# A spectral network with attention behind it: scale, shift and Gelu before the transposition, and a dense layer as four row tiles

## The chip, the cores and the metric

The kernel runs on one core of a Trainium2 chip, as one program. Its time is the device time in microseconds (us), given as the median of three runs; a profiled execution, taken apart from them, gives the span and all rows shown here.

## The reference, cut to what matters

128 images of 64 x 64 pixels with 3 channels pass a network with 32 channels, then an attention layer and a product-key layer work on its output. The change touches the network only:

```
h = layer_norm(x @ fc0_w + fc0_b, ln0_g, ln0_b)
for i in range(4):
    x1 = spectral_conv(h, w1, w2)                  # 12 x 24 frequencies kept, complex channel mixing
    x2 = einsum('bchw,oc->bohw', h, conv_w[i]) + conv_b[i]
    h = layer_norm(x1 + x2, ln_g[i], ln_b[i])      # over the 32 channels of a pixel
    if i < 3: h = gelu(h)
h = gelu(h @ fc1_w + fc1_b)                        # 32 -> 128
h = gelu(h @ fc2_w + fc2_b)                        # 128 -> 64
h = h @ fc3_w + fc3_b                              # 64 -> 1
```

All of it is float32.

## The kernel before, in words

`build` strings the stages together: `forward_pass` for layer -1 (the first pass), then for each of four layers `mix_pass` (the channel mixing of the kept frequencies) and a pass over all pixels: `forward_pass` for layers 0 to 2 (the middle passes) and `final_pass` for layer 3 (the last). Attention and the product-key layer follow. Stages are separated by a barrier of all engines, and each has its own buffers.

A pass goes over 32 quads of four images. A quad's 4 x 32 channels fill the 128 partitions, and its 4096 pixels are 32 tiles of 128, taken as 8 groups of four tiles, so that a group is 128 x 512 numbers, one PSUM bank. The order of work is written out by hand: each engine runs `body(q)` with eight slots, and in slot s it does its part for group s of the quad and for earlier groups by fixed lags (`q.back(s, lag)`). Engines meet by semaphores alone, and each takes its own instructions strictly in order. Where several waits stand before one instruction, all must hold.

A group in a middle pass goes this way. TensorE (`accumulate`, L504 and L508) adds up the inverse transform (for two groups at once, in even slots) and the 1x1 convolution; its output has pixels on the partitions and 16 blocks of 32 channels along the row. There are four such banks (`acc`), and a bank is written again only when `normalise` of its old group is done: an even group waits for the group three before it. ScalarE squares it (`squares`, L388), VectorE sums the squares over each pixel's channels (`sums`, L349), GpSimd adds epsilon (L315) and raises to the power -0.5 (L317; both are `root`), and VectorE multiplies the bank in PSUM by that (`normalise`, L356). TensorE transposes four tiles (`to_channels`, L518), which puts channels on the partitions; there ScalarE applies gain, shift and Gelu in one activation with per-partition scale and bias (`affine`, L400) and writes the result `hout`, which is stored for the next layer. TensorE transposes the same four tiles back (`to_pixels`, L527), VectorE copies them to `hb` (`copy_hb`, L366), and from there `forward` takes the row and column transforms (L547 to L576), whose PSUM banks `fp` are emptied by ScalarE and VectorE half and half (`evacuate`, L249). In the same slots the inverse transform of the next quad is prepared (`prepare`, L481 and L485, copied out by `z_copy`), in the same PSUM bank `turnp` that `to_channels` uses.

The SP queue loads constants, then for each quad the previous layer's h and the mixed spectrum, two quads ahead at most. ScalarE's queue issues the stores of h (in slot 3) and of the spectrum (slot 1). GpSimd's does roots only.

In the last pass VectorE first copies the accumulated bank to `raw` in SBUF (`copy_acc`, L751), normalises from there (L729, lag 1, right behind the root), and after `to_channels` applies gain and shift (`affine`, L758). The first dense layer contracts over 32 channels, so each of the four images is a matmul on a row tile of 32 partitions (`fc1`, L901). It is done as two pairs, each pair into the two banks `fc1p`, each emptied by one Gelu over 1024 columns (`gelu1`, L802). The second dense layer (`fc2`, L910) fills one of two banks for each pair by two column tiles of 64; a Gelu each (`gelu2`, L809). The third (`fc3`, L920), for two groups at once, has a bank of its own, and VectorE adds its bias (`finish`, L775).

Of the kernel before, what the change touches and what calls it, by code (L numbers as in the profile page):

```python
# [23 lines left out]
QI = 4  # L24
# [566 lines left out]

def final_pass(nc, layer, T):

    ZU = 7
    with ExitStack() as ctx:
# [23 lines left out]
        g1 = m.sb("g1", [128, 2, 2, 512])  # L619
# [45 lines left out]
        with nc.Block() as blk:  # L665
# [47 lines left out]
            def _(dve):  # L713
# [39 lines left out]
                def affine(q, g):  # L753
                    if q.exists:
                        n = unit(q, g)
                        wait(dve, ta_made, n + 1)
                        wait(dve, fc1_made, (n - 1) * 2)
                        dve.tensor_scalar(hln[:, g % 2, :], turnp[:, :], gain[:, 0:1], shift[:, 0:1], ALU.mult, ALU.add).then_inc(ln_made, 1)  # L758
# [9 lines left out]
                def finish(q, g):  # L768

                    if q.exists and g % 2 == 1:  # L770
                        pair = unit(q, g) // 2
                        wait(dve, fc3_made, pair + 1)
                        if g == 1:
                            wait(dve, out_stored[q.parity], q.uses(2) * 64)
                        dve.tensor_scalar(o1[:, q.parity, g // 2, :], fc3p[:, :], b3[:, 0:1], None, ALU.add).then_inc(out_biased, 1)  # L775
# [13 lines left out]
            def _(act):  # L789
# [7 lines left out]
                def gelu1(q, g, pair):  # L797
                    if q.exists:
                        n = unit(q, g) * 2 + pair
                        wait(act, fc1_made, n + 1)  # L800
                        wait(act, fc2_made, n - 1)
                        act.activation(g1[:, pair, :, :], fc1p[:, :, :], ACT.Gelu, bias=b1[:, 0:1]).then_inc(fc1_gelu, 1)  # L802

                def gelu2(q, g, pair):
                    if q.exists:
                        n = unit(q, g)
                        wait(act, fc2_made, n * 2 + pair + 1)
                        wait(act, fc3_made, n // 2 - 1)
                        act.activation(g2[:, (n // 2) % 2, 2 * (g % 2) + pair, :], fc2p[pair][:, :], ACT.Gelu, bias=b2[:, 0:1]).then_inc(fc2_gelu, 1)  # L809
# [28 lines left out]
            def _(pe):  # L838
# [55 lines left out]
                def fc1(q, g, pair):  # L894
                    if q.exists:
                        n = unit(q, g) * 2 + pair
                        wait(pe, ln_made, unit(q, g) + 1)
                        wait(pe, fc1_gelu, n)
                        for e in range(2):
                            i = 2 * pair + e  # L900
                            mm = pe.matmul(fc1p[:, e, :], w1[C * i:C * i + C, :], hln[C * i:C * i + C, g % 2, :], start=True, stop=True)  # L901
                        mm.then_inc(fc1_made, 1)

                def fc2(q, g, pair):
                    if q.exists:
                        n = unit(q, g) * 2 + pair
                        wait(pe, fc1_gelu, n + 1)
                        wait(pe, fc2_gelu, n - 1)
                        for e in range(2):
                            mm = pe.matmul(fc2p[pair][64 * e:64 * e + 64, :], w2[:, :], g1[:, pair, e, :], start=True, stop=True)  # L910
                        mm.then_inc(fc2_made, 1)

                def fc3(q, g):

                    if q.exists and g % 2 == 1:
                        pair = unit(q, g) // 2
                        wait(pe, fc2_gelu, pair * 4 + 4)
                        wait(pe, out_biased, pair)
                        for c in range(4):
                            mm = pe.matmul(fc3p[32 * c:32 * c + 32, :], w3[:, :], g2[:, pair % 2, c, :], start=True, stop=True)  # L920
                        mm.then_inc(fc3_made, 1)

                def body(q):
                    for s in range(GROUPS):
                        at = q + 1
                        fc1(*q.back(s, 3), 0)
                        inverse_rows(q, s)
                        prepare(at, s, q.n * GROUPS + s - 2)
                        convolve(q, s)
                        to_channels(*q.back(s, 2), at.n * ZU + min(s + 1, ZU) if at.exists else 0)  # L930
                        fc1(*q.back(s, 3), 1)
                        fc2(*q.back(s, 4), 1)
                        fc2(*q.back(s, 3), 0)
                        fc3(*q.back(s, 5))
# [1103 lines left out]
def build(nc, args, out):  # L2038
# [48 lines left out]
```

## Time and profile before

| | us |
|---|---|
| median of three runs | 13444.65 (13439.74 to 13445.83) |
| the profiled execution's own time | 13441.83 |
| its span | 13440.0 |
| TensorE busy (share of the span) | 12484.9 (93%) |
| VectorE busy | 9029.5 (67%) |
| ScalarE busy | 8373.5 (62%) |
| GpSimd busy | 4742.7 (35%) |

The profile records one execution. An engine's busy time is the union of its instructions' times; TensorE's matmuls overlap one another, so that the count times the mean is more than the busy time, and for a set of matmuls the distance from its start to the start of what follows (the pitch) says what it costs. PE is TensorE's matmuls, PEld its weight loads, DVE is VectorE, ACT ScalarE, POOL GpSimd, SP the queue that loads. L508 is line 508 of the kernel before. In a group's line, behind the busy time and the mean in ns, stand the time for which the engine had been idle just before it and what ended most of that.

The passes lie in the span at about these places: first pass up to 870 us; middle passes 1020 to 2120, 2290 to 3380 and 3550 to 4650; last pass 4830 to 6785; attention up to 7900; the product-key layer from there to the end. The mixing stages stand between.

### The profile page before, as it was taken

The numbers are of one execution on the slowest core, as the hardware profiler recorded it, in microseconds if no ns is written. First come the engines' busy times: TensorE is split into PE (matmuls) and PEld (weight loads), VectorE is DVE, ScalarE is ACT, GpSimd is POOL, SyncE is SP. The second block draws the span as 40 slices with busy tenths as digits, with TensorE's granted clock in tenths as the row PEclk, the third lists the DMA queues.
The fourth block names the chain that finished last, engine by engine and source line by source line (L and its number), as shares of the span: only waits on it lengthen the run. The fifth ranks groups of instructions, "written<-read, shape, count | busy, mean of one in ns | idle before, by whom it ended". The sixth has DMA issues, their size and how long they took to land. (4 is left out here: it accounts for less than half of the span.)

```text
span 13440.0 us, 214762 instructions
## 1 busy us (share of the span) xinstructions
PE 12484.9 (93%) x66080; PEld 7849.2 (58%) x66080; DVE 9029.5 (67%) x21833; ACT 8373.5 (62%) x16933; POOL 4742.7 (35%) x4689
## 2 busy tenths in 40 slices
PE   8979996999699879999969968999999999999999
PEld 4546775777577644444448854555555555555555
DVE  6754553555355534444468847888888888888887
ACT  5634552555255435555559955777777777777776
POOL 8956773777377624444410001111111111111110
PEclk9988997999799979999989988999999999999999
DMA  2254446443644441111100031000000000000000
GB/s 88 102 125 135 144 145 133 145 145 140 132 148 146 136 88 38 45 44 38 37 7 1 0 117 42 7 14 7 14 7 14 7 14 7 14 7 14 7 7 12
DMA packets 876897, 831.47 MB, mean 62 GB/s; under 512 B 625188, under 2 KB 821860, under 8 KB 838372
## 3 DMA queue, kind: packets, MB, share of 16 engines
q1 hardware_dynamic: 479524, 472.34, 12.3%
q10 hardware_dynamic: 396288, 346.06, 8.0%
q8 instruction: 511, 8.37, 0.3%
q14 instruction: 574, 4.70, 0.1%
HBM read 448.89 MB, written 369.43 MB: 61 GB/s over the span
## 5 line engine op out<-in xcount | busy, mean ns | idle before, releaser
L1978 PE MATMUL ff_kvp<-ff_w,ff_table 128*128 128x512 f32 x8192 | 4221.3, 597 | 0.3 <-ACT ff_kvt L1865 0.2
L1899 ACT ACTIVATE ff_e<-ff_sump,ff_minus 128x512 f32<-128x512 f32 x4096 | 2813.4, 687 | 1265.7 <-PE ff_sump L1970 1253.2
L1815 DVE SCALAR_TENSOR_TENSOR ff_w<-ff_sump,ff_e 128x512 f32<-128x512 f32 x4096 | 2790.3, 685 | 654.9 <-ACT ff_e L1899 612.8
L1970 PE MATMUL ff_sump<-ff_zt,ff_pick 128*128 128x512 f32 x4096 | 3214.2, 785 | 2.2 <-DVE ff_w L1815 1.1
L317 POOL TENSOR_TENSOR p_rstd<-p_ssq,p_powers 128x16 f32<-128x16 f32 x1024 | 2981.7, 2912 | 80.3
L1978 PEld LDWEIGHTS ff_kvp<-ff_w,ff_table 128*128 128x128 f32 x8192 | 1436.2, 190 | 716.8 <-issue 595.4
L1970 PEld LDWEIGHTS ff_sump<-ff_zt,ff_pick 128*128 128x128 f32 x4096 | 776.5, 190 | 1064.6 <-issue 745.8
L349 DVE TENSOR_REDUCE p_ssq<-p_square 128x16 f32<-128x512 f32 x1024 | 700.7, 684 | 844.3 <-ACT p_square L388 840.0
L400 ACT ACTIVATE p_hout<-p_turnp,p_shift,p_gain 128x512 f32<-128x512 f32 x1024 | 796.8, 778 | 470.8 <-PE p_turnp L518 341.6
L1733 POOL TENSOR_TENSOR ff_nthr<-ff_minus,ff_thr 128x1 f32<-128x1 f32 x512 | 98.0, 191 | 2423.6 <-DVE ff_thr L1806 2423.6
L388 ACT ACTIVATE p_square<-p_acc 128x512 f32<-128x512 f32 x1024 | 611.5, 597 | 518.7 <-PE p_acc L508 452.6
L508 PEld LDWEIGHTS p_acc<-p_wconv,p_hin 128*128 128x128 f32 x6144 | 753.0, 193 | 296.8 <-issue 296.5
L356 DVE TENSOR_TENSOR p_normed<-p_acc,p_rstd 128x512 f32<-128x512 f32 x1024 | 701.1, 685 | 243.9 <-POOL p_rstd L317 166.9
L1740 POOL TENSOR_TENSOR ff_cand<-ff_best 128x64 f32<-128x64 f32 (+1 forms) x1024 | 254.4, 270 | 1728.9 <-DVE ff_best L1775 1728.9
L802 ACT ACTIVATE p_g<-p_fc1p,p_b 128x1024 f32<-128x1024 f32 x512 | 570.6, 1114 | 470.6 <-PE p_fc2p L910 338.5
L508 PE MATMUL p_acc<-p_wconv,p_hin 128*128 128x128 f32 x6144 | 860.3, 283 | 0.0
L706 POOL TENSOR_TENSOR p_rstd<-p_ssq,p_powers 128x16 f32<-128x16 f32 x256 | 745.4, 2912 | 20.1
L366 DVE COPY p_hb<-p_tb 128x512 f32<-128x512 f32 x1024 | 697.6, 681 | 38.6 <-PE p_tb L527 38.6
L527 PE MATMUL p_tb<-p_ident,p_hout 128*128 128x128 f32 x4096 | 642.5, 280 | 81.9 <-ACT p_hout L400 44.8
L1251 DVE TENSOR_TENSOR at_p_lo<-at_p,at_p_hi 128x1024 fp32r<-128x1024 f32 x512 | 626.4, 1225 | 119.2 <-ACT at_p_hi L1296 110.5
L518 PEld LDWEIGHTS p_turnp<-p_ident,p_normed 128*128 128x128 f32 x4096 | 451.1, 141 | 428.0 <-issue 383.7
L1293 ACT ACTIVATE at_p<-at_score 128x512 f32<-128x512 f32 x1024 | 598.5, 591 | 150.3 <-PE at_score L1321 119.3
(239 smaller groups left out, 21815.5 us busy)
## 6 DMA issues: line engine op xcount, KB each, us to landing
h_odd<-p_hout ACTq DMA_DIRECT2D x64, 2048.0 KB, 6.3
p_hin<-h_odd SPq DMA_DIRECT2D x64, 2048.0 KB, 9.0
h_even<-p_hout ACTq DMA_DIRECT2D x64, 2048.0 KB, 6.3
p_hin<-h_even SPq DMA_DIRECT2D x64, 2048.0 KB, 8.8
spectrum_in<-p_xq ACTq DMA_DIRECT2D x256, 144.0 KB
m_xi<-spectrum_in SPq DMA_DIRECT2D x48, 768.0 KB, 11.4
spectrum_out<-m_yo ACTq DMA_DIRECT2D x48, 768.0 KB, 10.3
p_yq<-spectrum_out SPq DMA_DIRECT2D x128, 288.0 KB, 9.6
```

The costliest lines, as they stand in the source:

```text
L317: pool.tensor_tensor(rstd[:, g % 4, :], ssq[:, g % 4, :], powers[:, 1, :], ALU.pow).then_inc(rooted, 1)
L349: dve.tensor_reduce(ssq[:, g % 4, :], square[:, g % 2, :].rearrange("p (n c) -> p n c", c=C), AX.X, ALU.add).then_inc(summed, 1)
L356: dve.tensor_tensor(normed[:, g % 2, :].rearrange("p (n c) -> p n c", c=C), accs[g % 4][:, :].rearrange("p (n c) -> p n c", c=C), rstd[:, ...
L366: dve.tensor_copy(dst, tb[:, :].rearrange("p (t c n) -> p t c n", t=2, c=2)).then_inc(hb_copied, 1)
L400: act.activation(dst, src, ACT.Identity if first else ACT.Gelu, bias=shift[:, 0:1], scale=gain[:, 0:1]).then_inc(ln_made, 1)
L508: mm = pe.matmul(accs[g % 4][:, 128 * t:128 * t + 128], hin[:, q.parity, 128 * j:128 * j + 128], wconv[:, :], start=False, stop=(t == 3))
L527: mm = pe.transpose(tb[:, 128 * t:128 * t + 128], hout[:, q.parity, 128 * j:128 * j + 128], ident[:, :])
L706: pool.tensor_tensor(rstd[:, g % 4, :], ssq[:, g % 4, :], powers[:, 1, :], ALU.pow).then_inc(rooted, 1)
L1815: dve.scalar_tensor_tensor(out=w[:, c % 4, :], in0=sump[c % 3][:, :], scalar=0.0, in1=e[:, c % 4, :], op0=ALU.is_ge, op1=ALU.mult).then_in ...
L1899: act.activation(e[:, c % 4, :], sump[c % 3][:, :], ACT.Exp, bias=minus8[:, 0:1]).then_inc(exped, 1)
L1970: pe.matmul(sump[c % 3][:, :], pick[:, place % 2, c % 8, :], zt[:, b.parity, place, :], start=True, stop=True).then_inc(summed, 1)
L1978: pe.matmul(kvp[:, :], table[:, b.u, c, :], w[:, c % 4, :], start=(c == 0), stop=(c == KCH - 1)).then_inc(kv_made, 1)
```

## The change

`forward_pass` stays for the first pass. For layers 0 to 2 a new function, `middle_pass`, takes its place. Gain and shift are loaded along the row (each constant row broadcast to all partitions), and with pixels still on the partitions VectorE multiplies the normalised group by the gain (`scale`) and adds the shift (`shift_up`), two operations that read two SBUF operands each. ScalarE's Gelu then writes `hb` directly. The forward transform reads `hb` as before; `to_channels` transposes `hb` once, and ScalarE copies the result to `hout` for the store. `to_pixels` and `copy_hb` are gone. The lags are longer: normalise 2, scale 3, shift 4, Gelu 5, transposition and copy of `hout` 6. `normed` has four buffers for two, and the preparation of the next quad has a bank of its own. VectorE now does the copy out of the forward transform before `sums`, where it stood behind it.

In `final_pass`, `fc1p` has four banks, and the four matmuls of the first dense layer are issued together; the Gelus still take two banks each. `g1` is buffered by group. The second and the third dense layer share one bank, `late`, and the lags and the order within a slot are new on TensorE, ScalarE and VectorE.

The core of the diff, `middle_pass` where it differs from `forward_pass`, and `final_pass`:

```diff
+def middle_pass(nc, layer, T):
+        row = lambda v: v.rearrange("(o c) -> o c", o=1).broadcast_to([128, C])
+        loads += [(gain[:, :], row(T["ln_g"][layer])), (shift[:, :], row(T["ln_b"][layer]))]
...
+                def normalise(q, g):
+                        wait(dve, rooted, n + 1)
+                        wait(dve, hb_made, n - 3)
+                        dve.tensor_tensor(normed[:, g % 4, :].rearrange("p (n c) -> p n c", c=C),
+                                          accs[g % 4][:, :].rearrange("p (n c) -> p n c", c=C),
+                                          rstd[:, g % 4, :].unsqueeze(2).broadcast_to([128, 16, C]), ALU.mult).then_inc(norm_made, 1)
+                def scale(q, g):
+                        wait(dve, norm_made, unit(q, g) + 1)
+                        v = normed[:, g % 4, :].rearrange("p (n c) -> p n c", c=C)
+                        dve.tensor_tensor(v, v, gain[:, :].unsqueeze(1).broadcast_to([128, 16, C]), ALU.mult).then_inc(scaled, 1)
+                def shift_up(q, g):
+                        wait(dve, scaled, unit(q, g) + 1)
+                        v = normed[:, g % 4, :].rearrange("p (n c) -> p n c", c=C)
+                        dve.tensor_tensor(v, v, shift[:, :].unsqueeze(1).broadcast_to([128, 16, C]), ALU.add).then_inc(shifted, 1)
+                def body(q):                          # VectorE
+                    for s in range(GROUPS):
+                        shift_up(*q.back(s, 4))
+                        scale(*q.back(s, 3))
+                        normalise(*q.back(s, 2))
+                        f_copies(q, s)
+                        sums(q, s)
...
+                def gelu(q, g):
+                        wait(act, shifted, n + 1)
+                        wait(act, f_made, (q.n - 1) * FM + (1 if g < 4 else 4))
+                        wait(act, ta_made, n - GROUPS + 1)
+                        act.activation(dst, normed[:, g % 4, :].rearrange("p (t c n) -> p t c n", t=2, c=2), ACT.Gelu).then_inc(hb_made, 1)
+                def body(q):                          # ScalarE
+                    for s in range(GROUPS):
+                        gelu(*q.back(s, 5))
+                        squares(q, s)
+                        z_copy(q + 1, s)
+                        evacuate(act, copy, f_act, 0, q, s)
+                        if s == 1:
+                            store_x(q + -2)
+                        hout_copy(*q.back(s, 6))
+                        if s == 6:
+                            store_h(q + -1)
...
+                def to_channels(q, g):
+                        wait(pe, hb_made, unit(q, g) + 1)
+                        wait(pe, hout_copied, unit(q, g))
+                        for t in range(4):
+                            place, c = divmod(8 * (gg % 2) + 2 * t + par, 4)
+                            mm = pe.transpose(ta[:, 128 * t:128 * t + 128], hb[:, gg // 2, c, place, :], ident[:, :])
+                def body(q):                          # TensorE
+                    for s in range(GROUPS):
+                        accumulate(q, s)
+                        prepare(q + 1, s)
+                        to_channels(*q.back(s, 6))
+                        forward(q, s)
...
 def final_pass(nc, layer, T):
-        fc1p = m.ps("fc1p", [128, 2, 512])
-        fc2p = [m.ps(f"fc2p{k}", [128, 512]) for k in range(2)]
-        fc3p = m.ps("fc3p", [128, 512])
+        fc1p = m.ps("fc1p", [128, 4, 512])
+        late = m.ps("late", [128, 512])
...
                 def body(q):                          # VectorE
                     for s in range(GROUPS):
-                        normalise(*q.back(s, 1))
+                        finish(*q.back(s, 6))
                         z_copy(q + 1, s)
+                        normalise(*q.back(s, 2))
+                        affine(*q.back(s, 3))
                         copy_acc(q, s)
-                        finish(*q.back(s, 6))
                         sums(q, s)
-                        affine(*q.back(s, 2))
...
                 def body(q):                          # ScalarE
                     for s in range(GROUPS):
-                        gelu1(*q.back(s, 3), 0)
+                        gelu1(*q.back(s, 4), 0)
+                        gelu2(*q.back(s, 5), 0)
+                        gelu1(*q.back(s, 4), 1)
                         squares(q, s)
-                        gelu1(*q.back(s, 3), 1)
-                        gelu2(*q.back(s, 4), 1)
-                        gelu2(*q.back(s, 3), 0)
+                        gelu2(*q.back(s, 5), 1)
...
-                def fc1(q, g, pair):
+                def fc1(q, g):
+                        wait(pe, ln_made, n + 1)
+                        wait(pe, fc1_gelu, 2 * n)
+                        for i in range(QI):
+                            mm = pe.matmul(fc1p[:, i, :], w1[C * i:C * i + C, :], hln[C * i:C * i + C, g % 2, :], start=True, stop=True)
                 def fc2(q, g, pair):
                         wait(pe, fc1_gelu, n + 1)
-                        wait(pe, fc2_gelu, n - 1)
+                        wait(pe, fc2_gelu, n)
+                        wait(pe, out_biased, n // 4)
...
                 def body(q):                          # TensorE
                     for s in range(GROUPS):
-                        fc1(*q.back(s, 3), 0)
+                        fc1(*q.back(s, 4))
+                        fc3(*q.back(s, 6))
                         inverse_rows(q, s)
-                        prepare(at, s, q.n * GROUPS + s - 2)
+                        prepare(at, s, q.n * GROUPS + s - 3)
+                        fc2(*q.back(s, 5), 0)
+                        to_channels(*q.back(s, 3), at.n * ZU + min(s + 1, ZU) if at.exists else 0)
                         convolve(q, s)
-                        to_channels(*q.back(s, 2), at.n * ZU + min(s + 1, ZU) if at.exists else 0)
-                        fc1(*q.back(s, 3), 1)
-                        fc2(*q.back(s, 4), 1)
-                        fc2(*q.back(s, 3), 0)
-                        fc3(*q.back(s, 5))
+                        fc2(*q.back(s, 5), 1)
...
     for layer in range(LAYERS):
         mix_pass(nc, layer, T)
         if layer < LAYERS - 1:
-            forward_pass(nc, layer, T)
+            middle_pass(nc, layer, T)
```

## Rows read from the trace of the kernel before

**Rows 1.** The page, part 1: busy time, share of the span, instructions.
```profile
PE 12484.9 (93%) x66080; PEld 7849.2 (58%) x66080; DVE 9029.5 (67%) x21833; ACT 8373.5 (62%) x16933; POOL 4742.7 (35%) x4689
```

**Rows 2.** Stretches: length, busy time and count of PE, PEld, DVE, ACT, POOL, clock, DMA.
```profile
30.00:870.00 840.00, 764.67 (x4945) 438.56 (x4943) 596.67 (x959) 512.29 (x796) 792.00 (x511) 0.98 0.26 99
...
870.00:1020.00 150.00, 72.82 (x720) 68.12 (x720) 53.03 (x41) 19.66 (x48) 17.95 (x12) 0.63 1.03 158
...
1118.00:2047.00 929.00, 916.89 (x7063) 672.16 (x7062) 534.79 (x842) 524.28 (x842) 700.08 (x449) 1.00 0.41 145
...
5050.00:6600.00 1550.00, 1497.16 (x8095) 679.48 (x8095) 771.15 (x1117) 834.99 (x1040) 651.06 (x416) 1.00 0.13 42
```

**Rows 3.** Timeline of the SP queue: loads of h in a middle and the last pass.
```profile
1118.39 0.33 SPq L284 DMA_DIRECT2D p_hin<-h_odd  x1
...
2046.72 0.33 SPq L284 DMA_DIRECT2D p_hin<-h_odd  x1
...
4906.55 0.33 SPq L677 DMA_DIRECT2D p_hin<-h_even  x1
...
6638.01 0.33 SPq L677 DMA_DIRECT2D p_hin<-h_even  x1
```

**Rows 4.** Groups by line in a middle pass, 1400 to 1900 us.
```profile
L317 POOL TENSOR_TENSOR p_rstd<-p_ssq,p_powers 128x16 f32<-128x16 f32 x121 | 352.3, 2912 | 9.5
...
L356 DVE TENSOR_TENSOR p_normed<-p_acc,p_rstd 128x512 f32<-128x512 f32 x121 | 82.7, 683 | 12.5 <-PE p_turnp L518 11.8
...
L527 PE MATMUL p_tb<-p_ident,p_hout 128*128 128x128 f32 x484 | 75.5, 279 | 0.1
...
L315 POOL TENSOR_TENSOR p_ssq<-p_ssq,p_powers 128x16 f32<-128x16 f32 x120 | 26.3, 219 | 113.4 <-DVE p_ssq L349 113.4
```

**Rows 5.** Timeline of the same pass: start, length, engine, line, idle before.
```profile
1500.07 1.06 PE L508 MATMUL p_acc<-p_wconv,p_hin 128*128 128x128 f32 x8
...
1503.44 1.13 PE L504 MATMUL p_acc<-p_z,p_emat 49*128 49x512 f32 x4
...
1503.59 0.68 DVE L366 COPY p_hb<-p_tb 128x512 f32<-128x512 f32 x1
...
1504.18 0.68 DVE L356 TENSOR_TENSOR p_normed<-p_acc,p_rstd 128x512 f32<-128x512 f32 x1
...
1515.29 1.06 PE L508 MATMUL p_acc<-p_wconv,p_hin 128*128 128x128 f32 x8
...
1516.35 0.63 PE L527 MATMUL p_tb<-p_ident,p_hout 128*128 128x128 f32 x4
...
1516.82 1.04 PE L561 MATMUL p_fp<-p_ident,p_a 128*128 128x128 f32 x8
...
1518.22 1.13 PE L504 MATMUL p_acc<-p_z,p_emat 49*128 49x512 f32 x4
```

**Rows 6.** Groups by line in the last pass, 5100 to 6600 us.
```profile
L901 PE MATMUL p_fc1p<-p_hln,p_w 32*128 32x512 f32 x1608 | 453.1, 638 | 51.3 <-ACT p_g L802 51.3
...
L910 PE MATMUL p_fc2p<-p_g,p_w 128*64 128x512 f32 x1608 | 389.4, 605 | 0.0
...
L729 DVE TENSOR_TENSOR p_normed<-p_raw,p_rstd 128x512 f32<-128x512 f32 x201 | 139.2, 692 | 523.3 <-POOL p_rstd L706 523.3
...
L920 PE MATMUL p_fc3p<-p_g,p_w 128*32 128x512 f32 x800 | 106.5, 605 | 0.0
...
L775 DVE TENSOR_SCALAR p_o<-p_fc3p,p_b 128x512 f32<-128x512 f32 x101 | 74.9, 742 | 0.0
```

**Rows 7.** Timeline of the last pass: a root, the operation behind it, a dense pair.
```profile
5499.37 2.91 POOL L706 TENSOR_TENSOR p_rstd<-p_ssq,p_powers 128x16 f32<-128x16 f32 x1
...
5501.35 1.13 PE L901 MATMUL p_fc1p<-p_hln,p_w 32*128 32x512 f32 x4
...
5502.32 0.69 DVE L729 TENSOR_TENSOR p_normed<-p_raw,p_rstd 128x512 f32<-128x512 f32 x1 [2.61 <-POOL p_rstd L706]
...
5502.40 1.16 PE L881 MATMUL p_acc<-p_wconv,p_hin 128*128 128x128 f32 x8
```

More of the change, by code:

```diff
@@ L756, in affine @@
                         wait(dve, ta_made, n + 1)
-                        wait(dve, fc1_made, (n - 1) * 2)
+                        wait(dve, fc1_made, n - 1)
                         dve.tensor_scalar(hln[:, g % 2, :], turnp[:, :], gain[:, 0:1], shift[:, 0:1], ALU.mult, ALU.add).then_inc(ln_made, 1)
@@ L774, in finish @@
                             wait(dve, out_stored[q.parity], q.uses(2) * 64)
-                        dve.tensor_scalar(o1[:, q.parity, g // 2, :], fc3p[:, :], b3[:, 0:1], None, ALU.add).then_inc(out_biased, 1)
+                        dve.tensor_scalar(o1[:, q.parity, g // 2, :], late[:, :], b3[:, 0:1], None, ALU.add).then_inc(out_biased, 1)
                 def body(q):
                     for s in range(GROUPS):
-                        normalise(*q.back(s, 1))
+                        finish(*q.back(s, 6))
                         z_copy(q + 1, s)
+                        normalise(*q.back(s, 2))
+                        affine(*q.back(s, 3))
                         copy_acc(q, s)
-                        finish(*q.back(s, 6))
                         sums(q, s)
-                        affine(*q.back(s, 2))
                 quad_times(dve, body)
@@ L798, in gelu1 @@
                     if q.exists:
-                        n = unit(q, g) * 2 + pair
+                        n = unit(q, g)
                         wait(act, fc1_made, n + 1)
-                        wait(act, fc2_made, n - 1)
-                        act.activation(g1[:, pair, :, :], fc1p[:, :, :], ACT.Gelu, bias=b1[:, 0:1]).then_inc(fc1_gelu, 1)
+                        wait(act, fc2_made, 2 * (n - 1))
+                        act.activation(g1[:, g % 2, 2 * pair:2 * pair + 2, :], fc1p[:, 2 * pair:2 * pair + 2, :], ACT.Gelu,
+                                       bias=b1[:, 0:1]).then_inc(fc1_gelu, 1)
                 def gelu2(q, g, pair):
@@ L808, in gelu2 @@
                         wait(act, fc3_made, n // 2 - 1)
-                        act.activation(g2[:, (n // 2) % 2, 2 * (g % 2) + pair, :], fc2p[pair][:, :], ACT.Gelu, bias=b2[:, 0:1]).then_inc(fc2_gelu, 1)
+                        act.activation(g2[:, (n // 2) % 2, 2 * (g % 2) + pair, :], late[:, :], ACT.Gelu, bias=b2[:, 0:1]).then_inc(fc2_gelu, 1)
                 def store_out(q):
@@ L892, in to_channels @@
                         mm.then_inc(ta_made, 1)
-                def fc1(q, g, pair):
+                def fc1(q, g):
                     if q.exists:
[L896 to L901, printed above, removed]
+                        n = unit(q, g)
+                        wait(pe, ln_made, n + 1)
+                        wait(pe, fc1_gelu, 2 * n)
+                        for i in range(QI):
+                            mm = pe.matmul(fc1p[:, i, :], w1[C * i:C * i + C, :], hln[C * i:C * i + C, g % 2, :], start=True, stop=True)
                         mm.then_inc(fc1_made, 1)
@@ L907, in fc2 @@
                         wait(pe, fc1_gelu, n + 1)
-                        wait(pe, fc2_gelu, n - 1)
+                        wait(pe, fc2_gelu, n)
+                        wait(pe, out_biased, n // 4)
                         for e in range(2):
-                            mm = pe.matmul(fc2p[pair][64 * e:64 * e + 64, :], w2[:, :], g1[:, pair, e, :], start=True, stop=True)
+                            mm = pe.matmul(late[64 * e:64 * e + 64, :], w2[:, :], g1[:, g % 2, 2 * pair + e, :], start=True, stop=True)
                         mm.then_inc(fc2_made, 1)
@@ L917, in fc3 @@
                         wait(pe, fc2_gelu, pair * 4 + 4)
-                        wait(pe, out_biased, pair)
                         for c in range(4):
-                            mm = pe.matmul(fc3p[32 * c:32 * c + 32, :], w3[:, :], g2[:, pair % 2, c, :], start=True, stop=True)
+                            mm = pe.matmul(late[32 * c:32 * c + 32, :], w3[:, :], g2[:, pair % 2, c, :], start=True, stop=True)
                         mm.then_inc(fc3_made, 1)
```

289 lines of the change are left out of this document (288 added, 1 removed).

## The prediction, made blind

> **What bounds the kernel now.** The page's first part comes first [rows 1]: TensorE is busy 93% of the span, more than any other engine, but that is a mean over a dozen stages, so the next view is the busy time by stretches [rows 2]. The three middle passes (forward_pass for layers 0 to 2) keep TensorE busy 916.89 of 929 us at clock 1.00, with GpSimd at 700.08, VectorE at 534.79 and ScalarE at 524.28. The last pass has TensorE at 1497.16 of 1550 us. The first pass, which the change leaves alone, is the other kind: GpSimd 792.00 of 840 us. The third view is the SP queue [rows 3], because the load of h is issued once for each quad of images and so reads as a clock: 28 loads from 1118.39 to 2046.72 make 33.15 us for a quad of the middle passes, 29 from 4906.55 to 6638.01 make 59.71 us for one of the last. A quad is eight groups, so a middle group takes 4.14 us.
>
> I sum against the profiled execution's own 13,441.83 us (span 13,440.0); the median of the runs is 13,444.65, 3 us above it.
>
> **Middle passes: what goes.** The second set of four transposes (L527) goes. By its mean busy time [rows 4] it is 75.5/121 = 0.62 us a group. By pitch, from its start to the start of what follows, it is less: 16.35 to 16.82 is 0.47 us [rows 5]. I take 0.5 us, and 0.5 a quad more for one wait of TensorE that goes with it: 8 x 0.5 + 0.5 = 4.5, so TensorE alone would allow 33.15 - 4.5 = 28.6 us a quad. VectorE's copy of the transposed block goes too. ScalarE's gain, shift and Gelu becomes Gelu, and a plain PSUM copy comes later; with 524 of 929 us used [rows 2], one more operation of at most 0.8 us a group brings it to about 2.9 of 4.14 us, and it stays hidden.
>
> **Middle passes: what comes.** VectorE gets two tensor_tensor operations a group (scale, shift) in place of the copy. Both read two SBUF operands. By the nearest row, L729 with two SBUF inputs, each records 692 ns [rows 6]; back to back the pitch is 0.59 us (1503.59 to 1504.18) [rows 5]. If that were all, VectorE would have (534.79/929 x 4.14) + 0.6 = 3.0 us a group, and GpSimd has 2.912 + 0.219 = 3.13 [rows 4]. Both would fit under 28.6/8 = 3.6.
>
> The doubtful term is whether those two operations can run beside the root on GpSimd (eps added, then the power). In the middle passes a root is under way three quarters of the time [rows 2]. L356, which does run beside it now, reads one operand from PSUM. L729 reads two from SBUF, but always starts when its root has just ended: 5499.37 + 2.91 = 5502.28, then L729 at 5502.32, and 523.3 us of its idle time is that wait [rows 6, 7]. So no such pair runs at the same time in this trace, and its 692 ns is no evidence for the new place. The extra wait is bounded below by nothing and above by the whole root, 3.13 us a group. [...] Then GpSimd's 3.13, VectorE's two operations at 0.60 to 0.69, and four hand-overs at about 0.05 (the 0.04 just read) are in series: 3.13 + 1.2 to 1.38 + 0.2 = 4.5 to 4.7 us a group. [...] I take 4.6 us, 36.8 us a quad, and TensorE is no longer the bound: it waits, at an even group's accumulate, for the bank that normalise frees. Against 33.15 that is +3.65 us on 3 x 32 = 96 quads, **+350 us**.
>
> [...]
>
> **Smaller terms.** A middle pass issues 17 constant loads for 23, at 0.33 us as a load of h takes on the queue [rows 3]: -6 us over three passes, since its first work waits for the last of them. The depth of lag (hidden by four PSUM banks for the groups under way) and the store of h moved three slots back on ScalarE's queue cost nothing while ScalarE has 1.2 us a group to spare; what is queued behind that store are Gelu and squares, and without this cover it would be the 0.33 us of one DMA issue a quad, 32 us. ScalarE's two scalar operands go: nothing, as it isn't the bound.
>
> **Last pass.** Now each group takes two pairs of dense-one matmuls, of two row tiles each. A pair's pitch is 5501.35 to 5502.40, 1.05 us [rows 7]. After the change all four stand together. Rows show two tiles at once in this shape, and four column tiles at once in L920 (106.5 us over 100 sets of four, 1.07 us) [rows 6]. Between 1.05 us (all four together) and 2.1 us (no gain) I take the first. That removes 8 x 1.05 = 8.4 us a quad, and the wait of L901 for the Gelu, 51.3/201 x 8 = 2.0 us, as the fourfold bank is asked for only once. What comes back are waits on the one PSUM bank that dense two and dense three now share. In an odd slot dense three must be biased out (L775, 742 ns, with hand-overs 0.86) before dense two may write: a transposed set of 0.47 covers part in two slots (0.4 each), the longer prepare covers it in slot 1, nothing does in slot 7 (0.86): 1.7 us a quad. Dense three itself waits for the last Gelu of the slot before, about 0.15 x 4 = 0.6. Dense two's two pairs (L910, 389.4/402 = 0.97 each while adjacent [rows 6]) are now apart and cost a drained pitch of 1.05 or so, 1.3 a quad. 59.71 - 10.4 + 3.6 = 52.9, or **-6.8 x 32 = -218 us**, with ends at -340 (no new wait) and +60 (tiles not together). Normalise, moved behind z_copy, is there beside a root, but under the same exclusion it waits at most 1 us of a slot in which VectorE was idle longer; the extra lag adds some 5 us to the drain.
>
> **The sum.** 13,442 + 350 - 6 - 218 + 5 = 13,573, so **13,570 us**, 1.0% slower.
>
> **The rivals.** (1) *No exclusion.* Speaks for it that the power is mostly arithmetic: 16 columns take 2912 ns against 219 for the addition of as many [rows 4], so it may hold nothing for long. Then TensorE bounds at 28.6 plus its waits for a bank. From the end of TensorE's slot VectorE does spectral copy, sums, shift, scale and normalise before the even group behind the next slot may start: 4 x 0.6 + 0.68 + 0.2 = 3.3 us. The slots before such groups last 1500.07 to 1503.44, 3.37 less 0.47 = 2.9, and 1515.29 to 1518.22, 2.93 less 0.47 = 2.46 [rows 5]: waits of 0.4 and 0.85. 29.85 us a quad, -3.3 x 96 = -317, **12,905 us**. Against it is only that rows leave it open. It decides when scale and shift record 0.7 us with no idle ahead of them. [...] (3) *The change doesn't do what it says:* four row tiles run as two pairs. 8 x 1.05 x 32 = 269 us on top of either case: 13,840 or 13,175. (4) *The clock.* In the stage before the first middle pass, with TensorE busy 72.82 of 150 us, 0.63 was granted [rows 2]. If TensorE, at 28.6 of 36.8 us, fell to the lower level, 2 x 28.6 = 57 us a quad would add 2,300 us. Against it: gaps of a microsecond or so here, while in that stage it stood for longer, and the first pass, whose TensorE also waits, has 0.98.
>
> **How the numbers follow.** Forecast 0.55, rival 1 0.35, rival 2 0.04, rival 3 0.05, rival 4 0.01. That the exclusion is likelier than not is a judgement, for the rows leave it open. The forecast's own range, by 4.4 to 4.8 us a group and -290 to -150 in the last pass, is 13,370 to 13,740. As rival 1 lies on the other side with a third of the chance, the whole range is 12,850 to 13,740; what it leaves out is rivals 2 and 4, half of 3 and the edges. A measurement of this kernel can tell 0.2% (27 us) from no change. Faster: rival 1, its half of rival 3 and the low edge of the forecast, 0.38; within: 0.05; slower: 0.57.
>
> **What would show it.** Middle passes: loads of h 36.8 us apart; scale or shift with idle time ahead or a mean far over 0.7 us, though all they wait for is long done; no overlap in time of these with the power; TensorE near 78%. Loads 29 to 30 us apart and TensorE at 95% would be rival 1. Last pass: loads 53 us apart, and eight dense-one matmul records with a pitch near 1.1 us. I am wrong if the exclusion is absent, or if VectorE loses so much by it that another order holds.

## The result and the profile after

The changed kernel takes 12,894.41 us (median, 12,884.33 to 12,909.49) beside 13,445.24 for the kernel before: a ratio of 0.9592, interval 0.9575 to 0.9609, so 4.1% faster, or 551 us. The forecast was 13,570, slower. Its range (12,850 to 13,740) holds the time only because rival 1, *no exclusion*, was let into it; that rival gave 12,905.

Part 1 of the page of the changed kernel: busy time, share of the span, instructions.

```profile
span 12907.7 us, 208428 instructions
PE 11854.1 (92%) x63008; PEld 7450.5 (58%) x63008; DVE 9426.7 (73%) x22601; ACT 8490.8 (66%) x17701; POOL 4916.4 (38%) x4689
```

Against [rows 1] TensorE has 631 us less, VectorE 397 more and ScalarE 117 more. GpSimd has 174 more, although not one of its instructions was added (4689 in both): its operations have become longer. The profiled execution took 12,909.5 us, at the upper end of its runs, so its span is 532 us shorter than before's where the medians differ by 551.

Next the busy time by stretches, in the columns of [rows 2]: a middle pass, then the last pass.

```profile
1118.00:1900.00 782.00, 738.99 (x5736) 536.82 (x5720) 601.11 (x988) 518.84 (x988) 698.10 (x417) 1.00 0.46 160
4700.00:6000.00 1300.00, 1256.88 (x7816) 579.75 (x7808) 749.21 (x1076) 803.23 (x1002) 626.03 (x402) 1.00 0.15 48
```

TensorE is busy 738.99/782 = 94.5% of the middle pass, not the 78% of the forecast, at clock 1.00. The loads of h on the SP queue read as the clock of the stages again, as in [rows 3]: start, length, queue, line.

```profile
1132.84 0.33 SPq L703 DMA_DIRECT2D p_hin<-h_odd  x1
...
1944.92 0.33 SPq L703 DMA_DIRECT2D p_hin<-h_odd  x1
...
4717.93 0.33 SPq L1060 DMA_DIRECT2D p_hin<-h_even  x1
...
6120.58 0.33 SPq L1060 DMA_DIRECT2D p_hin<-h_even  x1
```

Both stretches hold 28 loads, so 812.08/27 = 30.08 us for a middle quad (33.15 before) and 1402.65/27 = 51.95 for one of the last pass (59.71 before). (Where the prediction says 28 and 29 loads it counts the spaces between 29 and 30 of them; its two periods are right.) That is -3.07 x 96 = -295 us and -7.76 x 32 = -248, together -543 of the span's -532. Stages that the change leaves alone gave nothing.

Where the forecast put the price can be read in the groups by line of 1400 to 1900 us, the view of [rows 4]: busy, mean ns of one, idle time ahead and what ended it.

```profile
L730 POOL TENSOR_TENSOR p_rstd<-p_ssq,p_powers 128x16 f32<-128x16 f32 x134 | 406.4, 3033 | 10.5
L768 DVE TENSOR_TENSOR p_normed<-p_normed,p_gain 128x512 f32<-128x512 f32 x133 | 92.0, 692 | 0.0
L760 DVE TENSOR_TENSOR p_normed<-p_acc,p_rstd 128x512 f32<-128x512 f32 x133 | 91.2, 685 | 14.3 <-POOL p_rstd L730 14.3
L774 DVE TENSOR_TENSOR p_normed<-p_normed,p_shift 128x512 f32<-128x512 f32 x133 | 90.5, 680 | 0.0
...
L728 POOL TENSOR_TENSOR p_ssq<-p_ssq,p_powers 128x16 f32<-128x16 f32 x133 | 45.8, 344 | 42.6 <-DVE p_ssq L752 42.6
```

Scale (L768) and shift (L774) take 692 and 680 ns with no idle time ahead of them: the sign that the prediction named for rival 1. What is longer is the other side, the power at 3033 ns for 2912 and the eps addition at 344 for 219 [rows 4]. A timeline of the same pass, cut to VectorE and GpSimd, shows how (start, length, engine, line, idle before):

```profile
1502.46 0.68 DVE L774 TENSOR_TENSOR p_normed<-p_normed,p_shift 128x512 f32<-128x512 f32 x1
1502.62 0.59 POOL L728 TENSOR_TENSOR p_ssq<-p_ssq,p_powers 128x16 f32<-128x16 f32 x1 [1.16 <-DVE p_ssq L752]
1503.06 0.71 DVE L768 TENSOR_TENSOR p_normed<-p_normed,p_gain 128x512 f32<-128x512 f32 x1
1503.30 3.24 POOL L730 TENSOR_TENSOR p_rstd<-p_ssq,p_powers 128x16 f32<-128x16 f32 x1
...
1504.88 0.68 DVE L774 TENSOR_TENSOR p_normed<-p_normed,p_shift 128x512 f32<-128x512 f32 x1
1505.48 0.68 DVE L768 TENSOR_TENSOR p_normed<-p_normed,p_gain 128x512 f32<-128x512 f32 x1
...
1506.51 0.21 POOL L728 TENSOR_TENSOR p_ssq<-p_ssq,p_powers 128x16 f32<-128x16 f32 x1
1506.57 0.69 DVE L760 TENSOR_TENSOR p_normed<-p_acc,p_rstd 128x512 f32<-128x512 f32 x1 [0.41 <-POOL p_rstd L730]
1506.80 2.91 POOL L730 TENSOR_TENSOR p_rstd<-p_ssq,p_powers 128x16 f32<-128x16 f32 x1
```

The eps addition that starts 0.16 us into a shift takes 0.59 us; the power that starts 0.24 us into a scale takes 3.24. Where they start beside L760, which reads one operand from PSUM, they take 0.21 and 2.91. And the second shift and scale, at 1504.88 and 1505.48, lie wholly inside a power and are not lengthened. So GpSimd pays a third of a microsecond or so at the start of a held operation, and VectorE pays nothing that can be seen.

Last, the waits of the changed kernel, first of 1400 to 1900 us, then of 4700 to 6000 (engine, tile and line, what it waited for: us in total, times, longest):

```profile
PE p_acc L898 <- DVE p_normed L760: 27.3, 49, 0.9
...
PEld p_late L1303 <- ACT p_g L1193: 77.7, 101, 0.8
PEld p_late L1294 <- ACT p_g L1185: 46.1, 25, 1.8
...
PE p_late L1294 <- DVE p_o L1158: 43.1, 75, 1.0
```

What TensorE's matmuls lose stands in the lines of PE; PEld is only the weight load ahead of them (at L1303 it waits 77.7 us, and PE has no wait there). In the middle pass TensorE still waits for the bank that normalise frees: 27.3/500 x 30.08 = 1.64 us a quad, where rival 1 said 1.25. In the last pass its only wait is the one for dense three's biased output, 43.1/25 quads = 1.7 us.

### The profile page after: what moved, and what is told of

Its sections match the earlier page's. It is cut to its first block and busy times, and to the rows that moved or that the text cites. A ratio compares the mean times of both kernels' runs of the same rounds, so it can differ in the third digit from the quotient of the medians.

```text
span 12907.7 us, 208428 instructions
## 1 busy us (share of the span) xinstructions
PE 11854.1 (92%) x63008; PEld 7450.5 (58%) x63008; DVE 9426.7 (73%) x22601; ACT 8490.8 (66%) x17701; POOL 4916.4 (38%) x4689
## 5 line engine op out<-in xcount | busy, mean ns | idle before, releaser
L730 POOL TENSOR_TENSOR p_rstd<-p_ssq,p_powers 128x16 f32<-128x16 f32 x768 | 2326.8, 3030 | 60.1
L797 ACT ACTIVATE p_square<-p_acc 128x512 f32<-128x512 f32 x768 | 459.3, 598 | 474.7 <-PE p_acc L902 474.7
L317 POOL TENSOR_TENSOR p_rstd<-p_ssq,p_powers 128x16 f32<-128x16 f32 x256 | 745.1, 2911 | 20.0
L1089 POOL TENSOR_TENSOR p_rstd<-p_ssq,p_powers 128x16 f32<-128x16 f32 x256 | 745.1, 2911 | 20.0
L1193 ACT ACTIVATE p_g<-p_late,p_b 128x512 f32<-128x512 f32 x512 | 347.3, 678 | 407.0 <-PE p_late L1294 407.0
L1294 PE MATMUL p_late<-p_g,p_w 128*64 128x512 f32 x2048 | 552.3, 616 | 63.2 <-DVE p_o L1158 58.5
L752 DVE TENSOR_REDUCE p_ssq<-p_square 128x16 f32<-128x512 f32 x768 | 518.9, 676 | 113.3 <-ACT p_square L797 100.1
L760 DVE TENSOR_TENSOR p_normed<-p_acc,p_rstd 128x512 f32<-128x512 f32 x768 | 526.5, 685 | 90.6 <-POOL p_rstd L730 90.0
L898 PE MATMUL p_acc<-p_z,p_emat 49*128 49x512 f32 x1536 | 441.9, 646 | 163.4 <-DVE p_normed L760 161.0
```

Of the source, the lines that this page charges most:

```text
L317: pool.tensor_tensor(rstd[:, g % 4, :], ssq[:, g % 4, :], powers[:, 1, :], ALU.pow).then_inc(rooted, 1)
L730: pool.tensor_tensor(rstd[:, g % 4, :], ssq[:, g % 4, :], powers[:, 1, :], ALU.pow).then_inc(rooted, 1)
L1089: pool.tensor_tensor(rstd[:, g % 4, :], ssq[:, g % 4, :], powers[:, 1, :], ALU.pow).then_inc(rooted, 1)
L1294: mm = pe.matmul(late[64 * e:64 * e + 64, :], w2[:, :], g1[:, g % 2, 2 * pair + e, :], start=True, stop=True)
```

## The experiments

**One half at a time.** The first kernel has the new middle pass and the old last pass, the second the old forward pass in the middle and the new last pass.

```
 # mid_only: final_pass as in the kernel before
-        fc1p = m.ps("fc1p", [128, 4, 512])
-        late = m.ps("late", [128, 512])
+        fc1p = m.ps("fc1p", [128, 2, 512])
+        fc2p = [m.ps(f"fc2p{k}", [128, 512]) for k in range(2)]
+        fc3p = m.ps("fc3p", [128, 512])
 ...
 # last_only: middle layers as in the kernel before
-            middle_pass(nc, layer, T)
+            forward_pass(nc, layer, T)
```

> Middle passes as in the changed kernel, last pass as before. Theory A (the two parts add up): the loads of h of the middle passes stand 30.07 us apart as in the changed kernel, 3.08 x 96 = 296 us less than before, so about 13,150 us. Theory B (the middle passes gain less by themselves, the last pass gives the rest, through the stage between or the clock): over 13,200 us.

> Middle passes as before, last pass as in the changed kernel. Theory A: loads 51.95 us apart for 59.71, 7.76 x 32 = 248 us less, so about 13,197 us, and its gain and that of the middle passes alone sum to the whole gain of 551 us within 15 us. Theory B: the sum of the two gains misses the whole by over 15 us.

Measured: the middle passes alone 13,140.37 us (ratio 0.9776, 0.9760 to 0.9793), with loads of h 30.09 us apart and those of the last pass at 59.71; the last pass alone 13,184.98 (0.9812, 0.9795 to 0.9828), with 33.17 and 51.95. Against 13,438.82 for the kernel before in the same comparison they gain 298 and 254 us, together 552: as much as the whole change gains. The halves add: neither takes from the other or gives to it. So the sign of the forecast was lost in the middle passes alone: +350 was forecast there and -298 came.

**Is it scale and shift that hold GpSimd, and what does that cost?** Scale and shift are replaced by a reduction of the same 512 columns into a scratch tile, which reads one SBUF operand in the same place of the same order. The kernel so leaves out gain and shift of the middle layers; it serves for timing alone.

```
-                        dve.tensor_tensor(v, v, gain[:, :].unsqueeze(1)..., ALU.mult).then_inc(scaled, 1)
+                        dve.tensor_reduce(spare[:, 0, g % 4, :], v, AX.X, ALU.add).then_inc(scaled, 1)
 ...
-                        dve.tensor_tensor(v, v, shift[:, :].unsqueeze(1)..., ALU.add).then_inc(shifted, 1)
+                        dve.tensor_reduce(spare[:, 1, g % 4, :], v, AX.X, ALU.add).then_inc(shifted, 1)
```

> The changed kernel, but scale and shift of the middle passes are left out; in their places stand reductions of the same 128x512 block into a scratch tile, which read one SBUF operand and take about as long (0.68 us). Theory A (GpSimd's operations are held at their start by a two-input operation of VectorE, but that isn't on the path): additions back at 0.219 and powers at 2.912 us in every record, the period still within 0.2 us of 30.07 and the time within 20 us of the changed kernel. Theory B (the held operations cost time): the period falls below 29.8 us. Theory C (the lengthening has another cause, such as more SBUF traffic): the long records of 0.6 and 3.24 us stay.

Measured: 12,860.61 us (0.9568, 0.9552 to 0.9584), 34 us under the changed kernel, with 29.74 us a quad. The two lines of GpSimd by themselves, of this kernel, 1400 to 1900 us (ns, least, median and most):

```profile
L729 POOL TENSOR_TENSOR p_ssq<-p_ssq,p_powers x134: 212/218/222, 1402.5 to 1898.3; 128x16 f32<-128x16 f32 x134
L731 POOL TENSOR_TENSOR p_rstd<-p_ssq,p_powers x135: 2911/2912/2914, 1399.6 to 1898.6; 128x16 f32<-128x16 f32 x135
```

Not one addition or power of the 269 is long any more, so scale and shift are what held them; that it is by their second SBUF operand is shown by trial b below, where a product with one leaves the power at 2910 ns. The bank wait fell from 27.3 to 23.3 us of 500. The sum of the held time before this edit was 8 x (0.125 + 0.121) = 2.0 us a quad, and a sixth of it, 0.35 x 96 = 34 us, reached the period (29.75 for 30.10 us over all three middle passes). The period is the firmer evidence here, since the intervals of the two kernels' ratios, 0.9552 to 0.9584 and 0.9575 to 0.9609, overlap. Theory A's records came, and with them theory B's period, under 29.8: the held operations are on the path, by a little.

**The same by itself.** A program without the network in which VectorE and GpSimd start together, each with its own list: eps-like additions and powers of 16 columns on GpSimd, against products of 512 columns on VectorE with one SBUF operand (trial b) or two (c), two of 4096 columns (d), 64 columns (h); additions of 2048 columns (f) and one power of 64 columns (g) against two of 512 columns; and each engine alone (a, e).

```
+    Probe(nc, "ta", nothing, roots(8))
+    Probe(nc, "tb", one(512, 48), roots(8))
+    Probe(nc, "tc", two(512, 48), roots(8))
+    Probe(nc, "td", two(4096, 8), roots(8))
+    Probe(nc, "te", two(512, 24), nothing)
+    Probe(nc, "tf", two(512, 40), long_adds(4))
+    Probe(nc, "tg", two(512, 32), roots(1, 64))
+    Probe(nc, "th", two(64, 96), roots(6))
```

> A program of its own, the network is left out: eight trials, VectorE and GpSimd side by side. GpSimd adds 16 columns and raises them to a power, eight times over: alone (trial a); beside VectorE multiplications of 512 columns with one SBUF and one PSUM operand (b); with two SBUF operands (c); with two SBUF operands of 4096 columns (d); of 64 columns (h). VectorE's two-operand multiplications alone (e), beside GpSimd additions of 2048 columns (f), beside one GpSimd power of 64 columns (g). [...]

Measured, in one run: each group of operations by itself (tile ta to th is the trial; ns, least, median and most):

```profile
L78 POOL TENSOR_TENSOR ta_pout<-ta_pin,ta_pwr x8: 2910/2910/2916, 10.4 to 33.4; 128x16 f32<-128x16 f32 x8
...
L78 POOL TENSOR_TENSOR tb_pout<-tb_pin,tb_pwr x8: 2909/2910/2911, 46.8 to 69.8; 128x16 f32<-128x16 f32 x8
...
L78 POOL TENSOR_TENSOR tc_pout<-tc_pin,tc_pwr x8: 3237/3239/3240, 86.6 to 112.3; 128x16 f32<-128x16 f32 x8
...
L54 DVE TENSOR_TENSOR tc_dst<-tc_src,tc_other x48: 677/679/707, 85.8 to 114.5; 128x512 f32<-128x512 f32 x48
...
L78 POOL TENSOR_TENSOR td_pout<-td_pin,td_pwr x8: 2909/4941/6973, 130.3 to 173.7; 128x16 f32<-128x16 f32 x8
...
L54 DVE TENSOR_TENSOR td_dst<-td_src,td_other x8: 4424/4433/4440, 125.7 to 156.3; 128x4096 f32<-128x4096 f32 x8
...
L86 POOL TENSOR_TENSOR tf_pout<-tf_pin,tf_pwr x4: 4821/4822/4998, 211.3 to 226.2; 128x2048 f32<-128x2048 f32 x4
...
L54 DVE TENSOR_TENSOR tf_dst<-tf_src,tf_other x40: 677/679/4984, 211.3 to 252.1; 128x512 f32<-128x512 f32 x40
...
L78 POOL TENSOR_TENSOR tg_pout<-tg_pin,tg_pwr x1: 10885/10885/10885, 263.7 to 263.7; 128x64 f32<-128x64 f32 x1
...
L54 DVE TENSOR_TENSOR tg_dst<-tg_src,tg_other x32: 677/679/808, 262.7 to 281.7; 128x512 f32<-128x512 f32 x32
```

In trial c, one product (a two-operand multiplication of VectorE) and the power that starts beside it:

```profile
90.04 0.70 DVE L54 TENSOR_TENSOR tc_dst<-tc_src,tc_other 128x512 f32<-128x512 f32 x1
90.27 3.24 POOL L78 TENSOR_TENSOR tc_pout<-tc_pin,tc_pwr 128x16 f32<-128x16 f32 x1
```

And the start of GpSimd's part in trial h:

```profile
292.32 13.13 DVE L54 TENSOR_TENSOR th_dst<-th_src,th_other 128x64 f32<-128x64 f32 x96
292.36 0.26 POOL L76 TENSOR_TENSOR th_pout<-th_pin,th_pwr 128x16 f32<-128x16 f32 x1 [5.80 <-DVE th_bank L34]
292.70 2.91 POOL L78 TENSOR_TENSOR th_pout<-th_pin,th_pwr 128x16 f32<-128x16 f32 x1
295.69 9.84 POOL L76 TENSOR_TENSOR th_pout<-th_pin,th_pwr 128x16 f32<-128x16 f32 x1
305.61 2.91 POOL L78 TENSOR_TENSOR th_pout<-th_pin,th_pwr 128x16 f32<-128x16 f32 x1
```

These lines show two sides. *GpSimd's:* with one SBUF operand on VectorE (b) a power takes what it takes alone, 2910 ns. With two of 512 columns (c) it is 3239, with two of 4096 columns (d) up to 6973, which is 2910 + 4063, most of the 4.43 us of a VectorE operation. After VectorE's series has ended, at 156.3 + 4.4 = 160.7 us, the powers of trial d are 2.91 again. So a power that starts during a two-operand operation of 512 or 4096 columns waits until that one is nearly through. That is also why the loss of 0.33 us is so even: the addition ahead of the power is itself held to the end of a product (260 ns at the median for 216 in trial a), so each of trial c's eight powers starts 0.23 to 0.24 us into the next (90.27 - 90.04). In the changed kernel all 50 held powers of 1400 to 1900 us stand behind a held addition, start 0.24 us into a scale and take 3.24. The price is what is left of VectorE's operation, and no constant. *VectorE's:* beside the powers of trial c none of 48 operations is over 707 ns, against at most 692 with GpSimd idle (e), and beside the power of 64 columns, which takes 10.9 us, none over 808. But beside an addition of 2048 columns (f, 4.82 us), an operation of 0.68 us takes 4984 ns, the whole addition. So a power of 16 columns holds VectorE for 0.03 us at most and one of 64 columns for 0.13, out of 2.91 and 10.9. The two engines do keep each other waiting in these trials, but a power does not keep VectorE waiting for its length, as the forecast's series of root, scale and shift supposes. What VectorE lost to a GpSimd operation rose with that operation's columns (0.03, 0.13 and 4.3 us for 16, 64 and 2048) and did not follow its time (2.9, 10.9 and 4.8 us); why, no run shows.

**Normalise ahead of shift and scale.** If TensorE's remaining wait is for the bank that normalise frees, then normalise is to come first in VectorE's slot; that also puts the one-operand operation where the eps addition and the power start.

```
                     for s in range(GROUPS):
+                        normalise(*q.back(s, 2))
                         shift_up(*q.back(s, 4))
                         scale(*q.back(s, 3))
-                        normalise(*q.back(s, 2))
```

> The changed kernel with one line moved: VectorE's normalise stands ahead of shift and scale in the middle passes. Theory A (what is lost in the middle passes now is TensorE's wait at an even group for the bank that normalise frees, 85.7 us in 500, since shift and scale stand ahead of normalise; and GpSimd's lengthened operations cost nothing): the wait goes, 28.7 us a quad for 30.07, 12,760 us; and GpSimd's operations are back at 0.22 and 2.91 us, as none starts beside a two-input operation any more. Theory B (GpSimd's root, 3.38 us a group where it is held, is what sets the period): normalise then waits for the root instead, the period stays at 29.5 us or more and the time over 12,840 us.

Measured: 12,768.18 us (0.9498, 0.9482 to 0.9514), 126 us under the changed kernel, with 28.64 us a quad (28 loads, 1128.45 to 1901.81). Of this kernel, the stretch of the middle pass, its waits for the bank and its groups from 1400 to 1900 us:

```profile
1118.00:1900.00 782.00, 774.40 (x6014) 563.05 (x6011) 630.62 (x1040) 549.27 (x1039) 680.42 (x439) 1.00 0.47 167
...
PE p_acc L898 <- DVE p_normed L760: 3.4, 17, 0.2
...
L730 POOL TENSOR_TENSOR p_rstd<-p_ssq,p_powers 128x16 f32<-128x16 f32 x141 | 410.4, 2910 | 11.0
...
L728 POOL TENSOR_TENSOR p_ssq<-p_ssq,p_powers 128x16 f32<-128x16 f32 x140 | 30.3, 217 | 55.3 <-DVE p_ssq L752 54.4
```

TensorE's wait fell from 27.3 to 3.4 us of 500, and TensorE is busy 99% of the stretch. (The 85.7 us of the expectation added the waits of PEld and PE; TensorE's own were 27.3.) The power is back at 2910 ns and the addition at 217, with scale and shift still in place: an order can avoid the held operations. By the periods the move gives 1.44 us a quad, 138 us, by the medians 126. Two things changed at once: at most 0.35 us a quad of it is that no operation is held, as one_input showed, and the rest is the shorter way to the freed bank. TensorE alone takes 774.40/782 x 28.64 = 28.4 us a quad; the prediction's 28.6 was near. One line moved, and it is the fastest of all these kernels but for one that equals it below: 5.0% faster than the kernel before.

**The last pass: four row tiles, or two pairs.** Dense one is issued as two pairs again, the second one behind prepare, with all else of the new last pass kept.

```
-                        for i in range(QI):
+                        for i in (2 * pair, 2 * pair + 1):
 ...
-                        fc1(*q.back(s, 4))
+                        fc1(*q.back(s, 4), 0)
 ...
                         prepare(at, s, q.n * GROUPS + s - 3)
+                        fc1(*q.back(s, 4), 1)
```

> The changed kernel, but the first dense layer goes back to two pairs of row tiles, the second pair issued behind the preparation; four banks, shared late bank and order stay. Theory A (four row tiles at once take the time of two): each pair costs 1.05 us by itself, so 1.05 x 8 = 8.4 us a quad more, 60.3 for 51.95, less up to 1.7 where the pair fills the wait for the biased output: 58.6 to 60.3, so 13,107 to 13,162 us. Theory B (the gain of the last pass came from the fourfold bank and the new order): within 60 us of the changed kernel.

Measured: 13,093.13 us (0.9743, 0.9729 to 0.9758), 199 us over the changed kernel; the quad of the last pass is 58.43 for 51.95, and 6.48 x 32 = 207. The two timelines beside each other, first of the changed kernel:

```profile
5205.07 1.08 PE L1294 MATMUL p_late<-p_g,p_w 128*64 128x512 f32 x4
5206.08 1.14 PE L1284 MATMUL p_fc1p<-p_hln,p_w 32*128 32x512 f32 x8
5207.16 1.07 PE L1303 MATMUL p_late<-p_g,p_w 128*32 128x512 f32 x8
```

then of this one:

```profile
5205.10 1.13 PE L1284 MATMUL p_fc1p<-p_hln,p_w 32*128 32x512 f32 x4
5206.16 1.08 PE L1294 MATMUL p_late<-p_g,p_w 128*64 128x512 f32 x4
...
5209.65 1.13 PE L1284 MATMUL p_fc1p<-p_hln,p_w 32*128 32x512 f32 x4
5210.74 1.06 PE L1303 MATMUL p_late<-p_g,p_w 128*32 128x512 f32 x8
```

Eight records of dense one (four tiles) have a pitch of 5207.16 - 5206.08 = 1.08 us, and four (one pair) have 1.06 to 1.09. Two more tiles cost at most 0.03 us. The time is a little under theory A's 13,107 to 13,162 and far over theory B. The price of the pairs is a full 8.4 us a quad (17.0 us from start to start for dense one, added up over 20 quads, for 8.6), of which 1.7 comes back: TensorE's wait for the biased output is gone from this kernel's list. In net 199 of the 248 us that the last pass gave hang on the four tiles standing together; how the other 49 divide among the fourfold bank and the new order was not tried.

**The store of the output.** In the last slot of a quad the waits show TensorE's weight load held 1.8 us by a Gelu (25 times, 46.1 us), and four DMA issues stand on ScalarE's queue there. Does issuing them by SP give anything, by itself and with normalise first?

```
 # sp, once a quad, for the same store in ScalarE's slot 7
+                    store_out(q + -2)
 ...
-                        if s == 7:
-                            store_out(q + -1)
```

> The changed kernel with the last pass's four stores of a quad's output issued by the SP queue instead of ScalarE's. Theory A (once a quad ScalarE's queue is busy for 1.7 us with these issues, the first Gelu is late by that and TensorE's second dense layer waits 1.8 us for it): 51.95 becomes 50.2 us a quad, 56 us less, about 12,838 us. Theory B (that wait is made up for in the slots behind it, or the SP queue holds back loads): within 20 us of the changed kernel.

> Normalise first in the middle passes, and the output's stores on the SP queue in the last. Theory A (the two are independent): 12,768 - 56 = 12,712 us. Theory B (the second brings nothing): 12,768 us.

Measured: 12,890.07 us (0.9591, 0.9576 to 0.9605) with the store by SP, 12,764.96 (0.9499, 0.9486 to 0.9512) with both. The differences to their counterparts, 12,894.41 and 12,768.18, are 4 and 3 us and can't be told from no change: theory B both times. The Gelu's own wait behind the DMA issues (43.6 us, 25 times) did go, and the period stayed at 51.95. TensorE's waits are still there, by the same amount, in the kernel with the store by SP:

```profile
PEld p_late L1293 <- ACT p_g L1196: 46.1, 25, 1.8
PE p_late L1293 <- DVE p_o L1169: 43.1, 75, 1.0
```

The weight load's 1.8 us is not what TensorE loses. The matmul behind it starts when dense three's output is biased out, 0.97 us late at 5182.90 in the changed kernel, and the DMA issues come after that, from 5186.52 on. This is why a wait of PEld is to be read with that of PE beside it.

## Why the prediction was wrong

- **The step that failed:** the 4.6 us a group, with root, scale and shift in series, and by it the +350 us. No run shows that term: scale and shift record 692 and 680 ns with no idle time ahead, also where they lie wholly inside a power (1504.88 and 1505.48), and the middle quad came to 30.08 us for 36.8. What the runs show in its place is that GpSimd waits at its start for a two-operand VectorE operation under way, which cost 0.35 us a quad (34 us in all, one_input), while the power does not hold VectorE for its length (at most 707 ns in trial c, 808 in trial g). VectorE was held for a whole GpSimd operation only beside an addition of 2048 columns (4984 ns, trial f). The root's power is another case: 2912 ns for 16 columns where the addition of as many takes 219 [rows 4]. The prediction set these two numbers side by side under rival 1 and still gave the series 0.55 to 0.35.
- **Rival 1 had the middle passes right.** TensorE alone 28.6 us: 28.4 in the changed kernel (738.99/782 x 30.08), and 28.4 with normalise first. Its waits for a bank 1.25: 1.64, of which 0.35 at most is the held GpSimd operations, as the quad without them is 29.74; these it had put at nothing. Its 3.3 us of VectorE work ahead of the freed bank was the right path; norm_first shortened it and took nearly all of the wait. That its 12,905 lies 11 us from the measured 12,894 is partly luck: it was some 20 us too fast in the middle passes (-317 for the -295 of the loads of h) and 30 too slow in the last (-218 for -248).
- **Rivals 3 and 4 did not come.** Rival 3: the four row tiles run at once (1.08 us). Rival 4: the granted clock is 1.00 in both stretches; the lower level that its 2 x 28.6 reckons with, half, was granted in the stage between the passes of the kernel before (0.50 from 870 to 930 us).
- **The last pass was mis-sized a little:** 52.9 us a quad forecast, 51.95 measured, -248 us for -218. The way to compare is TensorE's time from start to start, by line, added up over 20 quads of each trace. Dense one went from 16.9 to 8.6 us a quad (-8.3, forecast -8.4); the wait for the Gelu went wholly (-2.0, as forecast); the wait for the biased output is 1.7, as forecast. Dense two, apart, costs 0.9 more, not 1.3. The 0.6 for dense three was the term that was wrong: the weight load L1303 waits for the last Gelu (77.7 us), but TensorE itself shows no wait at L1303, and dense three costs 0.1 more. Not in the forecast were 0.6 less for the 1x1 convolution and the transposition of the normalised group and 0.5 more for the transposition in prepare. Together they make the -7.8; why these last three lines moved no run here shows. Normalise, which the prediction had wait up to 1 us beside a root, is not held: it takes at most 685 ns in the 200 operations from 4700 to 6000 us, and the one at 5182.66 starts inside a power that runs from 5181.33 to 5184.24.
- **The small terms** (constants, lag, store, drain) were forecast at -1 us together; the halves leave 5 us beside the 294 of their middle quads (3.06 x 96) and 6 beside the 248 of the last ones. That can't be told from nothing.
- **Not raised in the prediction:** the place of normalise within VectorE's slot, worth 126 us with the held operations that it spares. The path was in rival 1's working (copy, sums, shift, scale, then normalise), and its waits of 0.4 and 0.85 us were what a better order could save.

## What to carry to other kernels

Price two engines that may hold each other from both sides, and by a trial of the very pair rather than by how long an operation lasts: here GpSimd lost what was left of VectorE's operation when it started (0.33 us beside 512 columns, 4.06 beside 4096), and VectorE at most 0.13 us to a power of 10.9 us, but 4.3 to an addition of 4.8. Where such a price decides the sign of a forecast and no row shows the pair, a contrast like 2912 ns for a power of 16 columns and 219 for an addition of as many should weigh more than it did. In a slot of an engine that isn't the bound, try first what frees a buffer of the engine that is: here that gave 126 us.

## What the hardware showed unexpectedly

- A GpSimd operation was starved by short ones of VectorE, in one trial. In trial h an addition of 16 columns, issued among back-to-back two-operand products of 64 columns (0.21 us each), took 9.84 us: it ended when VectorE's series of 96 did, at 305.45. Between products of 512 columns it came through in 0.26 to 0.72 us. Why the first addition of trial h (0.26) and the power behind it (2.91) got in is open.
- Two streams of operations lock into step: as a held addition ends right behind a product, each power behind it starts at the same place in the next one and loses the same 0.33 us, in all eight cases of trial c and all 50 of the network's middle pass.
- Four row tiles of 32 rows and 512 columns have nearly the pitch of two, 1.08 us beside 1.06.
